# Setup of two cross attentions moved ahead, and another order of work inside the second

## What was changed

The latent projections run their four rounds unrolled. While they run, GpSimd clears the padding of the latent cross attention's tiles and sets its constants, and SyncE loads its constants, the transposed context of batch 0, and the context and mask of batches 0 to 2; the tiles live in a class that both stages share. The queries are loaded in the cross attention as before. Inside that stage the splitting of the key weights moves from ahead of the schedule into its first steps, and the bias matmul no longer waits for the gained weights.

In the wide stage only the padding of the context tile is cleared ahead of the first loads, mask and first chunk are loaded ahead of the queries, the other chunks behind them, and the waits for the remaining memsets are split. Its list ROUNDS has the same entries in another order.

```diff
+class ContextAhead:
+    def clear(self, pool):
+        nc.gpsimd.memset(self.raw[:, :, NKT - 1, :], 0.0)
+        nc.gpsimd.memset(self.xTr[:, :, self.S2:], 0.0)
+        nc.gpsimd.memset(self.mask8[:, :, self.S2:], 0).then_inc(sem("zeroed"), 1)
+        nc.gpsimd.memset(self.zero[:], 0.0)
...
+    def load_batch(self, sp, n):
+        if n == 0:
+            sp.wait_ge(self.m.sem("zeroed"), 1)
+            self.load_const(sp)
+            for c in range(4):
+                self.load_xT(sp, c, 0)
+        for c in range(4):
+            self.load_raw(sp, c, n, n)
+        self.load_mask(sp, n, n)
...
 # latent projections
                     load(b, r + 1)
+                    if b.number == 1:
+                        ahead.load_batch(sp, r)
...
-            with sp.Fori(0, R - 1) as r:
-                in_turn(work, streams, r, True)
-            in_turn(work, streams, R - 1, False)
+            assert R - 1 == DEEP
+            for r in range(R):
+                in_turn(work, streams, r, r < R - 1)
...
+        @block.gpsimd
+        def _(pool):
+            ahead.clear(pool)
...
 # latent cross attention, GpSimd
-            nc.gpsimd.memset(raw[:], 0.0)
-            nc.gpsimd.memset(xTr[:], 0.0)
-            nc.gpsimd.memset(mask8[:], 0)
...
 # ScalarE: from ahead of the schedule into entry SE of chunk 2
+                if early(n, 1) and c == 2:
+                    act.wait_ge(sem("wk_in"), 16 * 7)
+                    nc.scalar.activation(wh[:], wk[:, 0, :], ACT.Copy)
...
 # VectorE: into entry Y of chunk 3
+                if early(n, 1) and c == 3:
+                    split_weights()
...
 # wide cross attention
-        ROUNDS = [("Ln", 0), ("Ln", 1), ("V0", 0), ("X", 2), ("A", 0), ("B", 0), ("B", 1), ("A", 1), ("Q2", 0), ("K", 1), ("V1", 0),
-                  ("A", 2), ("B", 2), ("B", 3), ("S", 3), ("A", 3), ("PV", 0), ("A", 4), ("PV", 1), ("A", 5), ("PV", 2), ("PV", 3),
-                  ("A", 6), ("B", 4), ("B", 5), ("A", 7), ("X", 3), ("K", 2), ("Sn", 0), ("V0", 1), ("PV", 4), ("A", 8), ("B", 6),
-                  ("B", 7), ("A", 9), ("K", 3), ("F1", 0), ("PV", 5), ("B", 8), ("A", 10), ("V1", 1), ("B", 9), ("A", 11), ("V0", 2),
-                  ("Qn", 0), ("A", 12), ("F2", 0), ("PV", 6), ("PV", 7), ("PV", 8), ("V1", 2), ("A", 13), ("Sn", 1), ("B", 10), ("B", 11),
-                  ("A", 14), ("V0", 3), ("PV", 9), ("Xn", 0), ("A", 15), ("Sn", 2), ("B", 12), ("Xn", 1), ("mred", 0), ("PV", 10),
-                  ("V1", 3), ("Q1n", 0), ("Kn", 0), ("PV", 11), ("PV", 12), ("F0", 0), ("M", 0)]
+        ROUNDS = [("Ln", 0), ("Ln", 1), ("V0", 0), ("X", 2), ("K", 1), ("K", 2), ("B", 0), ("B", 1), ("A", 0), ("V1", 0), ("S", 3),
+                  ("A", 1), ("PV", 0), ("A", 2), ("B", 2), ("B", 3), ("A", 3), ("PV", 1), ("F1", 0), ("Q2", 0), ("V0", 1), ("X", 3),
+                  ("A", 4), ("B", 4), ("B", 5), ("Sn", 0), ("A", 5), ("PV", 2), ("A", 6), ("PV", 3), ("A", 7), ("B", 6), ("B", 7),
+                  ("A", 8), ("K", 3), ("V1", 1), ("Xn", 0), ("PV", 4), ("PV", 5), ("Qn", 0), ("V0", 2), ("A", 9), ("B", 8), ("B", 9),
+                  ("A", 10), ("PV", 6), ("A", 11), ("PV", 7), ("V1", 2), ("F2", 0), ("A", 12), ("B", 10), ("B", 11), ("A", 13), ("Sn", 1),
+                  ("PV", 8), ("PV", 9), ("A", 14), ("V0", 3), ("V1", 3), ("B", 12), ("A", 15), ("Q1n", 0), ("mred", 0), ("PV", 10),
+                  ("PV", 11), ("Xn", 1), ("Sn", 2), ("Kn", 0), ("PV", 12), ("M", 0), ("F0", 0)]
...
-            for c in range(4):
-                load_ctx(c, 0)
-            load_small(0)
+            sp.wait_ge(sem("padded"), 1)
+            load_mask(0)
+            load_ctx(0, 0)
+            sp.wait_ge(sem("zeroed"), 1)
+            load_queries(0)
+            for c in range(1, 4):
+                load_ctx(c, 0)
...
-            nc.gpsimd.memset(raw[:], 0.0)
-            nc.gpsimd.memset(mask8[:], 0)
+            nc.gpsimd.memset(mask8[:, S2:], 0)
+            nc.gpsimd.memset(raw[:, :, S2:], 0.0).then_inc(sem("padded"), 1)
             nc.gpsimd.memset(qf[:], 0.0).then_inc(sem("zeroed"), 1)
-            nc.gpsimd.memset(augk[:], 0.0)
...
-            nc.gpsimd.memset(val[:], 1.0).then_inc(sem("set"), 1)
-            pool.wait_ge(sem("set"), 6)
+            nc.gpsimd.memset(val[:, :, :, :, 16:VW], 1.0).then_inc(sem("ones"), 1)
+            nc.gpsimd.memset(augk[:], 1.0).then_inc(sem("set"), 1)
+            pool.wait_ge(sem("set"), 2)
```

More of the change, by code:

```diff
@@ L203, in latent_projections @@
+def latent_projections(nc, consts, x, ln_g, ln_b, qn_g, kn_g, WqT, WlkvT, qT, klT, vl, ahead):
     N, D = x.shape
@@ L369, in _, with latent_cross_attention @@
                 b.chain.leave(R, PER)
[L374 to L379, removed]
+def latent_cross_attention(nc, ctx, m, ahead, ctx_x, qT, klT, vl, oT):
     NB, S2, DC = ctx_x.shape
@@ L393, in latent_cross_attention @@
     STEADY = 12
[L394 to L462, removed]
[7 rows of a table removed]
[L471 to L522, removed]
-            if chain:
[L524 to L535, removed]
-        def tiles(c):
-            t0, nt = CHUNKS[c]
-            return t0, nt, t0 * KEYS, nt * KEYS
-        block = ctx.enter_context(nc.Block())
-        @block.sync
-        def _(sp):
-            sp.dma_start(ident[:], consts["ident"]).then_inc(sem("const_in"), 16)
-            sp.dma_start(w_raw[:], WkvT.rearrange("(h p) n -> p h n", p=H)).then_inc(sem("const_in"), 16)
-            sp.dma_start(gcol[:], g).then_inc(sem("const_in"), 16)
-            sp.dma_start(bcol[:], b).then_inc(sem("const_in"), 16)
-            def load_raw(c, n, t):
@@ new lines, in latent_cross_attention @@
+    sem = m.sem
+    ident = ahead.ident
+    raw = ahead.raw
+    xTr = ahead.xTr
+    xh = m.sbuf("xh", [128, PAD], F32R)
+    xl = m.sbuf("xl", [128, PAD], F32R)
+    xhl = m.sbuf("xhl", [128, PAD], F32R)
+    xhs = m.sbuf("xhs", [96, PAD], F32R)
+    stats = m.sbuf("stats", [128, NKT, 6])
+    moments = m.sbuf("moments", [128, NKT, 2])
+    lnv = m.sbuf("lnv", [128, NKT])
+    nlr = m.sbuf("nlr", [128, DEEP, NKT])
+    sig = m.sbuf("sig", [128, NKT, 96], F32R)
+    eps = ahead.eps
+    w_raw = ahead.w_raw
@@ new lines, in latent_cross_attention @@
+    gcol = ahead.gcol
+    bcol = ahead.bcol
+    bwide = ahead.bwide
+    even = ahead.even
+    zero = ahead.zero
+    wf = m.sbuf("wf", [H + 1, 2, 512])
+    wk = m.sbuf("wk", [128, 3, 256])
+    wh = m.sbuf("wh", [128, 256], F32R)
+    wl = m.sbuf("wl", [128, 256], F32R)
+    whh = m.sbuf("whh", [128, 256], F32R)
+    wls = m.sbuf("wls", [96, 256], F32R)
+    bh = m.sbuf("bh", [128, 256], F32R)
+    ksb = m.sbuf("ksb", [128, 2, 4, 256])
+    ksq = m.sbuf("ksq", [128, 4, 256])
+    kss = m.sbuf("kss", [128, 2, 16])
@@ new lines, in latent_cross_attention @@
+    krn = m.sbuf("krn", [128, 2, 16])
+    ktmp = m.sbuf("ktmp", [128, 16])
+    khat = m.sbuf("khat", [128, 4, 256])
+    kT = m.sbuf("kT", [128, 2, 2, PAD])
+    kTr = m.sbuf("kTr", [128, 2, 2, 4 * KEYS], F32R)
+    klTr = m.sbuf("klTr", [128, 2, 2, L], F32R)
+    klf = m.sbuf("klf", [128, DEEP, 2, L])
+    qblk = ahead.qblk
+    qblkr = m.sbuf("qblkr", [128, 2, 2, 128], F32R)
+    vlat = ahead.vlat
+    mask8 = ahead.mask8
+    mbias = m.sbuf("mbias", [128, 2, PAD], BF16)
+    augk = ahead.augk
@@ new lines, in latent_cross_attention @@
+    augq = m.sbuf("augq", [96, 256], BF16)
+    maxes = m.sbuf("maxes", [128, 2, 2, 5])
+    most = m.sbuf("most", [128, 2])
+    neghi = m.sbuf("neghi", [128, 2], BF16)
+    negmax = ahead.negmax
+    junk = m.sbuf("junk", [128, 2, 4 * KEYS], BF16)
+    P = m.sbuf("P", [128, 2, 512])
+    rden = m.sbuf("rden", [128, 2])
+    accn = m.sbuf("accn", [128, 2, DC + 1])
+    latn = m.sbuf("latn", [128, 2, 128])
+    accT = m.sbuf("accT", [H + 1, 2, 2, 128])
+    o_sb = m.sbuf("o_sb", [128, 2, 2, 128])
@@ new lines, in latent_cross_attention @@
+    ring = [m.psum(f"ring{k}", [128, 512]) for k in range(4)]
+    sc = [m.psum(f"sc{k}", [128, 512]) for k in range(2)]
+    acc = m.psum("acc", [128, 2, DC + 1])
+    latents = m.psum("latents", [128, 512])
+    acc2 = latents[:, 0:258].rearrange("p (o n) -> p o n", o=2)
+    ROUNDS = [("R", 0), ("K", 1), ("Q", 0), ("B", 0), ("X", 3), ("RS", 1),
[7 rows of a table added]
+    OF_B = ("B", "PV", "F0")
+    OF_LAST = ("F1", "F2")
+    OF_NEXT = {"Yn": "Y", "YAn": "YA", "YBn": "YB", "STn": "ST", "SEn": "SE", "Xn": "X", "Kn": "K", "RSn": "RS"}
@@ new lines, in latent_cross_attention @@
+    FILLS = []
+    for kind, c in ROUNDS:
+        if kind in ("K", "Kn"):
+            FILLS += [(("K", c, h), "k_out", 8, 2 * c + h, 1 + (kind == "Kn")) for h in range(2)]
+        elif kind == "KT":
+            FILLS += [((kind, c, h), "kT_out", 8, 2 * c + h, 1) for h in range(2)]
+        elif kind == "A":
+            FILLS += [((kind, c, h), "maxed", 9, 2 * c + h, 1) for h in range(2)]
+        elif kind == "AL":
+            FILLS += [((kind, c, 0), "maxed", 9, 8, 1)]
+        elif kind in ("ST", "STn"):
```

(227 more changed lines are left out.)

713 lines of the change are left out of this document (283 added, 430 removed), and 14 rows, old and new, of the table ROUNDS.

## What the kernel has to compute

```python
# layer 0: 4 heads of 64; keys and values from the context and from the latents
xn, ln = layernorm(ctx), layernorm(latents)
q = ln @ Wq.T
k, v = split(concat([xn @ Wkv.T, ln @ Wlkv.T], axis=1))
attn = softmax(mask(rmsnorm(q) * SCALE @ rmsnorm(k).T))
out = (attn @ v) @ Wo.T + bo
...
# layer 1: 16 heads of 16; keys and values from the context alone
q, k, v = x @ Wq, ctx @ Wk, ctx @ Wv        # masked softmax as above, then @ Wo
```

## Baseline

| what | value |
|---|---|
| median of 3 runs | 3585.74 us |
| the profiled execution's own time | 3592.71 us |
| its span | 3590.9 us |
| TensorE busy | 2949.3 us (82%) |
| VectorE busy | 2525.7 us (70%) |
| ScalarE busy | 1940.9 us (54%) |
| GpSimd busy | 581.8 us (16%) |

### Its profile

One profiled execution on the slowest core, in us unless ns is written; L12 is line 12 of the kernel. 1 busy time (PEld: TensorE's weight loads), 2 busy tenths in 40 slices (PEclk: granted clock), 3 DMA queues, 4 the chain that ended last, 5 costly groups with the idle time before them and its releaser, 6 DMA issues. The chain is left out here.

```text
span 3590.9 us, 103850 instructions
## 1 busy us (share of the span) xinstructions
PE 2949.3 (82%) x36990; PEld 2536.2 (71%) x36990; DVE 2525.7 (70%) x7510; ACT 1940.9 (54%) x4178; POOL 581.8 (16%) x721
## 2 busy tenths in 40 slices
PE   4439999999999996666637999999999999944298
PEld 3328999989999985444426888888888888733176
DVE  5558899989899892676746777778778777556311
ACT  1126777767777763323314667677677676622121
POOL 0133333333333230000021000000000000000123
PEclk8659999999999998767758999999999999966599
DMA  1132333333333222000011211111111112041570
GB/s 62 50 90 75 85 84 86 82 86 82 86 85 88 81 55 73 12 21 15 18 39 35 52 42 44 48 42 50 42 42 50 45 39 52 9 137 47 175 204 16
DMA packets 248622, 227.03 MB, mean 63 GB/s; under 512 B 82372, under 2 KB 241381, under 8 KB 247984
## 3 DMA queue, kind: packets, MB, share of 16 engines
q1 hardware_dynamic: 234784, 208.81, 21.2%
q0 software_dynamic: 13328, 11.56, 1.1%
HBM read 187.00 MB, written 33.42 MB: 61 GB/s over the span
## 5 line engine op out<-in xcount | busy, mean ns | idle before, releaser
L2034 DVE CUSTOM_DVE_ANT_0 xb_junk<-xb_ring,xb_mbias 128x372 bf16<-128x372 f32 (+2 forms) x1024 | 542.0, 572 | 193.3 <-PE xb_ring L1941 189.4
L1872 ACT ACTIVATE xb_P<-xb_sc 124x1024 f32<-124x1024 f32 (+1 forms) x416 | 405.1, 1022 | 215.7 <-PE xb_sc L1964 215.7
L879 PE MATMUL xa_acc<-xa_raw,xa_P 124*128 124x193 f32 x1664 | 315.6, 330 | 7.0 <-ACT xa_P L754 6.4
L1912 PE MATMUL xb_ring<-xb_whi,xb_xst 128*124 128x256 f32 (+1 forms) x1248 | 306.2, 296 | 6.2 <-issue 4.2
L1912 PE MATMUL xb_ring<-xb_xst,xb_whi 128*128 128x372 f32 (+2 forms) x768 | 261.5, 368 | 41.9 <-DVE xb_xst L2013 35.4
L1964 PE MATMUL xb_sc<-xb_qs,xb_kf 32*124 32x128 f32 x6656 | 280.5, 272 | 0.1
L879 PEld LDWEIGHTS xa_acc<-xa_raw,xa_P 124*128 124x128 f32 x1664 | 266.4, 189 | 18.4 <-ACT xa_P L754 12.0
L1941 PE MATMUL xb_ring<-xb_khi,xb_qhi 32*128 32x372 f32 (+2 forms) x1024 | 273.7, 439 | 4.8 <-DVE xb_maxes L2034 2.0
L1964 PEld LDWEIGHTS xb_sc<-xb_qs,xb_kf 32*124 32x124 f32 x6656 | 257.6, 182 | 0.3 <-issue 0.2
L1981 PE MATMUL xb_acc<-xb_P,xb_val 124*17 124x64 f32 x13312 | 243.8, 220 | 1.8 <-ACT xb_P L1872 1.2
L1912 PEld LDWEIGHTS xb_ring<-xb_whi,xb_xst 128*124 128x124 f32 (+1 forms) x1248 | 219.7, 185 | 32.5 <-issue 18.8
(11 more groups left out here) (432 smaller groups left out, 7744.7 us busy)
## 6 DMA issues: line engine op xcount, KB each, us to landing
xa_raw<-in_ctx SPq DMA_DIRECT2D x64, 279.0 KB
ex_w<-in_W SPq DMA_DIRECT2D x16, 1024.0 KB, 11.2
xa_raw<-in_ctx SPq DMA_DIRECT2D x32, 372.0 KB
xa_xTr<-in_ctxT SPq DMA_DIRECT2D x64, 186.0 KB
xb_raw<-in_ctxT SPq DMA_DIRECT2D x64, 186.0 KB, 2.9
xa_xTr<-in_ctxT SPq DMA_DIRECT2D x32, 248.0 KB, 2.7
xb_raw<-in_ctxT SPq DMA_DIRECT2D x32, 248.0 KB
xa_mask<-in_mask SPq DMA_DIRECT2D x32, 200.1 KB
```

Source lines behind the costliest of these rows:

```text
L879: i = nc.tensor.matmul(acc[:, o, :], w, raw[0:KEYS, t3, t, :], start=t == 0 and o == 0, stop=t == NKT - 1, skip_group_check=True)
L1872: nc.scalar.activation(P[0:w, pbuf(t, p), :].rearrange("p (r n) -> p r n", r=4), sc[0:w, :, half], ACT.Exp).then_inc(sem("exped"), 1)
L1912: i = nc.tensor.matmul(out, l, r, start=k == 0, stop=k == 4)
L2034: v.tensor_tensor_reduce(out=junk[:, k, 0:w], in0=ring[f % 3][:, 0:w], in1=mbias[:, p, k0:k0 + w], scale=1.0, scalar=-3.0e38, op0=ALU.add, ...
```

## Measured

Run time went down by 1.6%.

The kernel after takes 3528.05 us (median of 4 runs, 3524.24 to 3533.14) against 3586.78 us before, measured beside it. The ratio is 0.9837 with an interval of 0.982 to 0.9854, that is 52 to 65 us gained, 58.7 by the medians. The profiled execution took 3524.24 us, its span is 3522.3 us, and it is the fastest of the four.

A forecast was written before the change was run, and what follows sets the result against it. TensorE, busy 941.63 of 950 us in the wide cross attention, was taken as the bound there, and setup as the bound in both heads. 3585.7 - 34 - 15 - 6 = 3531 us, range 3508 to 3555.

The forecast's parts named there:

- The first head was sized at 34 us: Latent cross attention's head: 34 of the 65 us before the first key projection go, as memsets, constants and loads move earlier.
- the setup that must stay: First head: stage boundary about 4 us, plus gained weights, their splitting and three chunks of VectorE statistics, 25 to 28 us together.
- stores queueing behind them: Latent projections: loads placed there could lengthen them by a few microseconds, as stores queue behind the loads.
- The second head was sized at 15 us: Wide stage's head, 31 us to its first projection: weights, first chunk and splitting should need about 16 us, 15 gained.
- clearing the raw context tile alone held the loads back: Wide stage's head: clearing the raw tile alone delays the loads; clearing only padding leaves about 16 us, 15 gained.
- The order was sized at 6 us: Wide stage's list of rounds: the new order gains 0.2 us a round, 6 us in 30.
- the runs of like matmuls on TensorE: Wide stage: 29 runs per round in either order, so no gain from fewer switches.
- The step that the forecast gave for it: Wide stage: joined key projections cut some of 1.3 us weight-load idle a round; splitting gives some back; net 0.2 us.
- The way to the other side: Wide stage: rounds wait 2 us longer for VectorE, 60 us against 49 from heads, ending at 3597 us; slower: 0.03.

## Looking back

### Why the time came out near the forecast, though two of its reasons did not hold

**The main cause.** The heads of the two cross attentions, the time from a stage's start until its pipeline of batches runs, carry the gain. With the new heads and the old order of the list the kernel took 3531.61 us against 3587.41, a gain of 55.8 us where the whole change brought 58.7 beside its own runs. With the new order alone it took 3584.96.

**The first head was sized at 34 us and brought 43.6.** The forecast took the 65 us from the latent projections' last matmul to the first key projection, and left 29 to 32 of them for the setup that must stay. It named no rows for these; 28.3 us stayed. To that projection the gain was 37.4 us (227.7 to 190.3), of which 0.2 us came from the latent projections ahead of it. But the head ends later, where score tiles flow: at 276.6 us before, 233.0 after. What set that end before was SyncE's queue, busy from 184.3 to 250.4 us with the loads of three batches, and then the transposed context of batch 1, for which VectorE waited 7.65 us. With the memsets cut and the loads left in the stage, the queue reached that context at 236.8 us and the first score tile came at 262.7, 13.9 us sooner than before. With the weight pieces also issued 10 us sooner, the first key projection came 10.7 us sooner and the first score tile only 1.6, at 261.1; the queue had reached the context at 234.8, 2.0 us sooner. In all three kernels the score tile thus comes 26 us behind that point of the queue. In the kernel after, the queue gets there at 188.6, 44 us ahead of the score tile, and sets the head no longer. So about 14 us came from smaller memsets. The remaining 30 go by subtraction to setup and loads moved into a stage that has room for them, with about 4 us for the new place of the splitting among them; no run moved the loads alone. The term that failed is the size, because the milestone was the wrong one.

**The loads cost the stage ahead nothing.** The forecast allowed a few microseconds for stores queueing behind them. The latent projections ended at 162.1 us with the loads in them and at 162.3 without, in one trace each.

**The second head was sized at 15 us and brought 17.4, for another reason than given.** The forecast said that clearing the raw context tile alone held the loads back, and with them the head. That clearing takes 2.77 us. Ahead of the first steps of the wide stage ScalarE sat idle for 17.5 us until GpSimd's last memset, that of the value tile, was done, which it needed only much later: one semaphore stood for the whole series. The kernel with the raw and mask tiles cleared in full and the loads as late as before, but without that wait, reached its first projection 18.8 us after the stage began, against 31.2 before and 13.7 after. Of the 17.4 us, 12.4 therefore belong to the other memsets, shortened and waited for apart, and 5.1 to the clearing of padding alone with the earlier loads that it allows, which is what the forecast had in mind. A near size had hidden a wrong step. The first projection is an early milestone here too: counted from the first memset to the last denominator matmul, the new head made the stage 14 us shorter in the old order (1262.5 against 1276.7, the mean of three traces) and 17 in the new one (1255.5, the mean of two, against 1272.4).

**The order was sized at 6 us and brought about 4.** The forecast counted the runs of like matmuls on TensorE, 29 in either order of the list, and this rightly spoke against a large gain. Over eight traces the wide stage took 1244.6 to 1248.6 us in the old order and 1241.2 to 1243.2 in the new one, 4.2 us between the means, some 0.13 us a round over 32 batches instead of 0.2. By the times the order alone brought 2.5 us, with an interval of 0 to 7. The step that the forecast gave for it did not hold. The idle time ahead of the key projections' weight loads, which joining these projections was to cut, did fall by 8.3 us in 400, or 0.8 us in each of the 10.5 rounds there. But it came back ahead of other weight loads: 4.4 us of it ahead of those of the scores for the maxima (12.8 to 17.2 us), and over all weight loads the idle time was 64.5 us before and 65.5 after. The two kernels in which only the heads or only the order is changed show the same, 64.3 us with the old order and 65.3 with the new. What the order does gain has no cause shown.

**The way to the other side** was that the joined projections fill the three-bank ring and lengthen each round by 2 us. No trace shows it: the stage is shorter in all four kernels with the new order.

**The sum.** The two traced executions differ by more than the medians: their spans are 3590.9 and 3522.3 us, 68.6 apart. Of these, 43.4 us are gained by the last score tile of the latent cross attention and 19.7 inside the wide stage. The other 5.6 lie between, in the gated attention that the change leaves alone. From that last score tile to the wide stage's first memset the kernel before took 481.9 us, the kernel after 476.3, and the other six traces 480.0 to 483.7. (The latent cross attention ends near 1394 us in the kernel before, where its last store is issued, and not near 1440.) So that one trace was short in a stretch that the change does not touch, and about 63 us are left for the change, inside the interval of the times, 52 to 65. Between these 63 and the 58.7 by the medians 4 us are not assigned; single runs of the kernel after spread over 9 us. The forecast's terms sum to 55 us: the first head was nearly 10 us too small, the second 2 too small and the order 2 too large. That the time came within 3 us of the forecast is therefore in part luck.

### What to carry to other kernels

Look for the end of a head where the steady state begins, not at its first matmul: here a milestone in between moved by 10.7 us and the end by 1.6. When a stage must load several batches before it runs, the queue that issues the loads is a resource with a length of its own, 66 us here, and it can run under a stage that has room for it. Before idle time ahead of one group of weight loads is counted as a gain, ask where it will go: here it moved to other groups, and the sum stayed. Give each consumer of a memset its own semaphore, clear only what no load overwrites, and let no engine wait for the last of a series when it needs the first.
